# Convolution rows taken from the normalised rows through DRAM, landmark projections in halves, and no convolution step ahead of the inverse

### What is the reference?

```python
x = layernorm(dense)                       # (4, 1024, 128)
q, k, v = split(x @ qkv_w)                 # 8 heads of 64
q_l, k_l = means of q * scale, k over 32 rows each   # 32 landmarks a head
attn1 = softmax(q @ k_l.T); attn2 = softmax(q_l @ k_l.T); attn3 = softmax(q_l @ k.T)
z = attn2.T / (max(abs(attn2).sum(-1)) * max(abs(attn2).sum(-2)))   # maxima over all batches and heads
for _ in range(6):
    xz = attn2 @ z
    z = 0.25 * z @ (13 * I - xz @ (15 * I - xz @ (7 * I - xz)))
out = attn1 @ (z @ (attn3 @ v)) + depthwise_conv33(v)    # only batch 0 is used further on
enc = out @ out_w + out_b + x
```

### What does the change do?

- A DRAM tensor `normed` takes the eight normalised tiles of batch 0 as soon as they are ready. The windows xw are loaded from it, so they arrive normalised, and their own layernorm (11 windows) goes. Their loads are issued later, behind those of the taps.
- The statistics of batch b+1 are computed ahead of the landmark sums of batch b-1 and of the scaling of batch b+1; the buffers for statistics are doubled and moved.
- The projections Gq are made in two halves (even and odd heads). The second half now stands behind the transposes of x_bd and the column sums.
- `CONV_EARLY` goes from 4 to 0: all 22 convolution steps stand beside the stages of the inverse, and the table lays them out from stage 1 to stage 13 instead of 11.

```diff
+    normed_dram = nc.dram_tensor("normed", (N, D), F32)
...
+        stats, o2 = at("stats", [P, 2 * TB, 6], F32, o)
+        mv, o2 = at("mv", [P, 2 * TB, 2], F32, o2)
+        rstd, o2 = at("rstd", [P, 2 * TB], F32, o2)
...
-        CONV, CONV_EARLY = 2 * NWIN, 4
+        CONV, CONV_EARLY = 2 * NWIN, 0
...
+        def slot_of(b):
+            return slice((b % 2) * TB, (b % 2 + 1) * TB)
...
-            sp.wait_ge(s["win_zeroed"], 2)
-            sp.dma_start(xw[PAD:P, 0, :], dense[0, 0:P - PAD, :]).then_inc(s["win_loaded"], 16)
-            inner = bass.AP(dense.tensor, dense.offset + (WIN - PAD) * D, [[D, P], [WIN * D, NWIN - 2], [1, D]])
-            sp.dma_start(xw[:, 1:NWIN - 1, :], inner).then_inc(s["win_loaded"], 16)
-            last = N - ((NWIN - 1) * WIN - PAD)
-            sp.dma_start(xw[0:last, NWIN - 1, :], dense[0, N - last:N, :]).then_inc(s["win_loaded"], 16)
+            sp.wait_ge(s["Xn_ready"], TB)
+            sp.dma_start(normed_dram.ap().rearrange("(t p) d -> p t d", p=P), X[:, tiles_of(0), :]).then_inc(s["Xn_stored"], 16)
 
             sp.wait_ge(s["taps_padded"], 1)
             sp.dma_start(taps_dram[:, :], taps_pad[:]).then_inc(s["taps_moved"], 16)
             sp.wait_ge(s["taps_moved"], 32)
             sp.dma_start(band[:], bass.AP(taps_dram, 0, [[1, P], [NTAP, H], [1, WIN]]))\
                 .then_inc(s["taps_moved"], 16)
+            sp.wait_ge(s["win_zeroed"], 2)
+            sp.wait_ge(s["Xn_stored"], 16)
+            sp.dma_start(xw[PAD:P, 0, :], normed_dram[0:P - PAD, :]).then_inc(s["win_loaded"], 16)
+            inner = bass.AP(normed_dram, (WIN - PAD) * D, [[D, P], [WIN * D, NWIN - 2], [1, D]])
+            sp.dma_start(xw[:, 1:NWIN - 1, :], inner).then_inc(s["win_loaded"], 16)
+            last = N - ((NWIN - 1) * WIN - PAD)
+            sp.dma_start(xw[0:last, NWIN - 1, :], normed_dram[N - last:N, :]).then_inc(s["win_loaded"], 16)
...
-            std(B, NWIN)
             act.wait_ge(s["lscores_read"], 1)
...
+            batch_stats(0)
             for b in range(B):
                 batch_norm(b)
+                if b == 0:
+                    pad_taps()
+                if b + 1 < B:
+                    batch_stats(b + 1)
                 if b:
                     landmark_sums(b - 1)
-                else:
-                    pad_taps()
             landmark_sums(B - 1)
-
-            dve.wait_ge(s["win_loaded"], 48)
-            layernorm(lambda t: xw[:, t, :], lambda t: xw[:, t, :], NWIN, s["win_ready"])
...
-            for odd in range(2):
+            def g_step(odd):
                 r = slice(DH * odd, DH * odd + DH)
                 for k, l in enumerate((klT, qlT)):
                     for h in range(odd, H, 2):
                         m = pe.matmul(PS[:, 1, (k * H + h) * LM:(k * H + h + 1) * LM], wT[r, k, h // 2, :],
                                       l[r, h // 2, 0:LM], start=True, stop=True)
                 m.then_inc(s["g_in_psum"], 1)
...
+            g_step(0)
             pe.wait_ge(s["xbd_ready"], G)
             for g in range(G):
                 m = pe.transpose(PS[:, 0, g * P:(g + 1) * P], x_bd[:, g, :], ident[:])
             m.then_inc(s["xbdT_in_psum"], 1)
-            pe.wait_ge(s["ident_made"], 2)
             pe.wait_ge(s["A2_ready"], 1)
             pe.matmul(PS[:, 0, 256:512], blockones[:], A2[:, G:G + H, :].rearrange("p h j -> p (h j)"),
                       start=True, stop=True).then_inc(s["colsum_in_psum"], 1)
+            pe.wait_ge(s["g_in_psum"], 1)
+            g_step(1)
...
                 if n == 0:
-                    pe.wait_ge(s["win_ready"], NWIN)
+                    pe.wait_ge(s["win_loaded"], 48)
                     pe.wait_ge(s["prep_copied"], 7)
```

More of the change, by code:

```diff
@@ L185, in sandwich_kernel @@
         rows_in, o = at("rows_in", [NCOL, P], F32, o)
-        stats, o = at("stats", [P, 12, 6], F32, o)
-        mv, o = at("mv", [P, 12, 2], F32, o)
-        rstd, o = at("rstd", [P, 12], F32, o)
         w2_at = -(-o // 32) * 32
@@ L296, in sandwich_kernel @@
             small_loaded taps_padded ident_made pool_step dve_step
-            Xn_ready win_ready xT_in_psum xT_copied
+            Xn_ready Xn_stored xT_in_psum xT_copied
             lm_summed lscores_in_psum lscores_read A2_exped A2_ready
@@ L642, in _, with std @@
         def _(act):
-            def std(k, n):
-                act.wait_ge(s["var_ready"], k + 1)
-                act.activation(rstd[:, 0:n], mv[:, 0:n, 1], ACT.Sqrt, bias=eps_sb[:, 0:1]).then_inc(s["std_ready"], 1)
+            def std(b):
+                act.wait_ge(s["var_ready"], b + 1)
+                act.activation(rstd[:, slot_of(b)], mv[:, slot_of(b), 1], ACT.Sqrt, bias=eps_sb[:, 0:1]).then_inc(s["std_ready"], 1)
             act.wait_ge(s["eps_made"], 2)
-            std(0, TB)
+            std(0)
             def xT_copy(g):
@@ L656, in _ @@
             xT_copy(1)
-            std(1, TB)
+            std(1)
             for k in range(3):
@@ L668, in _ @@
                 if g == 3 or g == 5:
-                    std((g + 1) // 2, TB)
+                    std((g + 1) // 2)
                 if g == 5:
@@ L957, in pad_taps, with batch_stats @@
                 dve.tensor_copy(taps_pad[:, WIN - 1:WIN - 1 + TAPS], taps_sb[:, ::-1]).then_inc(s["taps_padded"], 1)
[L959 to L963, removed]
+            def batch_stats(b):
+                dve.wait_ge(s[f"x_loaded{b}"], 16)
+                k = (b % 2) * TB
+                for t in range(TB):
+                    ds.mark(dve.bn_stats(stats[:, k + t, :], x[:, b * TB + t, :]))
                 ds.wait()
-                for t in range(n):
-                    i = dve.bn_aggr(mv[:, t, :], stats[:, t, :])
+                for t in range(TB):
+                    i = dve.bn_aggr(mv[:, k + t, :], stats[:, k + t, :])
                 i.then_inc(s["var_ready"], 1)
[L968 to L973, removed]
-            def batch_norm(b):
-                dve.wait_ge(s[f"x_loaded{b}"], 16)
-                layernorm(lambda t: x[:, b * TB + t, :], lambda t: X[:, b * TB + t, :], TB, s["Xn_ready"])
+            def batch_norm(b):
+                k = (b % 2) * TB
+                dve.wait_ge(s["std_ready"], b + 1)
+                ds.done(dve.reciprocal(rstd[:, slot_of(b)], rstd[:, slot_of(b)]))
+                for t in range(TB):
+                    dve.tensor_scalar(X[:, b * TB + t, :], x[:, b * TB + t, :], mv[:, k + t, 0:1], rstd[:, k + t:k + t + 1],
+                                      ALU.subtract, ALU.mult).then_inc(s["Xn_ready"], 1)
             def landmark_sums(b):
@@ L981, in landmark_sums @@
                 dve.reduce_sum(lmT[:, b * LM:(b + 1) * LM],
-                               xT[:, b * N:(b + 1) * N].rearrange("p (l m) -> p l m", m=N // LM), AX)\
-                    .then_inc(s["lm_summed"], 1)
+                               xT[:, b * N:(b + 1) * N].rearrange("p (l m) -> p l m", m=N // LM), AX)                    .then_inc(s["lm_summed"], 1)
+            batch_stats(0)
             for b in range(B):
                 batch_norm(b)
+                if b == 0:
+                    pad_taps()
+                if b + 1 < B:
+                    batch_stats(b + 1)
                 if b:
                     landmark_sums(b - 1)
-                else:
-                    pad_taps()
             landmark_sums(B - 1)
-            dve.wait_ge(s["win_loaded"], 48)
-            layernorm(lambda t: xw[:, t, :], lambda t: xw[:, t, :], NWIN, s["win_ready"])
             dve.wait_ge(s["ident_made"], 4)
@@ L1467, in _ @@
             pe.wait_ge(s["prep_copied"], 10)
-            pe.wait_ge(s["prep_copied"], 5)
             for odd in range(2):
@@ L1491, in _ @@
                 m.then_inc(s["g_in_psum"], 1)
-                if not odd:
-                    pe.wait_ge(s["g_in_psum"], 1)
+            g_step(0)
             pe.wait_ge(s["xbd_ready"], G)
```

### Where does the old version spend its time?

How to read it: one execution, slowest core, us unless ns; L and a number is a source line. 1 busy time by engine, 2 the same in 40 slices (tenths; PEclk the granted TensorE clock), 3 DMA queues, 4 the chain that set the end, 5 groups by cost and what they waited for, 6 DMA issues and landing times.

```text
span 629.5 us, 13017 instructions
## 1 busy us (share of the span) xinstructions
PE 480.2 (76%) x4432; PEld 402.4 (64%) x4432; DVE 338.7 (54%) x1358; ACT 244.9 (39%) x668; POOL 212.4 (34%) x235
## 2 busy tenths in 40 slices
PE   2589899885947856248789899789998999998600
PEld 2376677344937846225787698684798977997500
DVE  4973821326892993666656445656254730147434
ACT  1424431243211200331656366256554654655402
POOL 3000000007777775005037040374076500076071
PEclk9658999995977987557789999799998999997955
DMA  8590000060000001405434256262175842684211
GB/s 244 152 282 2 1 1 1 0 267 2 4 1 3 4 2 45 125 2 184 132 122 145 72 166 179 84 192 89 30 225 167 243 128 84 190 253 138 73 52 46
DMA packets 75777, 65.04 MB, mean 103 GB/s; under 512 B 10161, under 2 KB 60602, under 8 KB 75714
## 3 DMA queue, kind: packets, MB, share of 16 engines
q1 hardware_dynamic: 52290, 47.64, 25.6%
q0 software_dynamic: 6656, 8.44, 4.7%
q10 hardware_dynamic: 16768, 8.13, 4.4%
HBM read 41.63 MB, written 22.55 MB: 102 GB/s over the span
## 4 chain that ended last, share of the span: by engine, by line
PE 54%; DVE 30%; issue 6%; ACT 5%; POOL 2%; DMA 1%; SPq 1%; POOLq 0%; ACTq 0%; DVEq 0%
PE PS L1808 10%; PE PS L1819 9%; PE PS L1780 5%; DVE oht L1134 4%; PE PS L1791 4%; DVE onehot L1154 3%; PE PS L1692 2%; PE PS L1645 2%; PE PS L1515 2%; PE PS L1563 2%; POOL yg L631 2%; DVE sh L1342 2%; DVE st L1202 2%; PE PS L1695 2%; PE PS L1745 1%
## 5 line engine op out<-in xcount | busy, mean ns | idle before, releaser
L855 ACT ACTIVATE gT<-PS,biasT 128x128 f32<-128x128 f32 x368 | 103.6, 367 | 70.9 <-PE PS L1808 70.9
L603 POOL DMA_INDIRECT gathered<-scores,idx x80 | 81.2, 1015 | 116.0 <-DMA scores<-dstage 91.9
L1808 PE MATMUL PS<-xsT,w1t 128*128 128x128 f32 x736 | 106.5, 293 | 14.9 <-issue 8.2
L1808 PEld LDWEIGHTS PS<-xsT,w1t 128*128 128x128 f32 x736 | 97.1, 206 | 19.0 <-issue 18.8
L631 POOL DMA_INDIRECT yg<-result,pos_i x64 | 60.9, 952 | 126.0 <-DMA result<-yt 68.0
L1819 PE MATMUL PS<-w,gT 128*128 x736 | 100.3, 282 | 0.5 <-ACT gT L855 0.5
L619 POOL DMA_INDIRECT sorted<-X,pos_i x64 | 64.5, 1007 | 106.4 <-DVE pos_i L1305 87.3
L1819 PEld LDWEIGHTS PS<-w,gT 128*128 128x128 f32 x736 | 93.1, 199 | 1.0 <-issue 0.9
L1332 DVE COPY yt<-PS 128x256 f32<-128x256 f32 (+1 forms) x48 | 19.7, 412 | 80.2 <-PE PS L1819 77.1
L1692 PE MATMUL PS<-qkp,oht 128*128 128x32 bf16 x1152 | 37.2, 179 | 0.0
L1325 DVE COPY xsT<-PS 128x256 f32<-128x256 f32 (+1 forms) x48 | 19.4, 408 | 31.4 <-PE PS L1799 31.1
(11 more groups left out here) (276 smaller groups left out, 754.9 us busy)
## 6 DMA issues: line engine op xcount, KB each, us to landing
w1t<-in_L_ffn_W_dram SPq DMA_DIRECT2D x92, 256.0 KB, 3.0
xs<-sorted SPq DMA_DIRECT2D x44, 128.0 KB, 3.1
result<-yt ACTq DMA_DIRECT2D x44, 128.0 KB, 2.8
scores<-dstage SPq DMA_DIRECT2D x8, 512.0 KB, 2.6
sorted<-zeros SPq DMA_DIRECT2D x2, 1472.0 KB, 12.8
x<-in_L_attn_dense_dram SPq DMA_DIRECT2D x4, 512.0 KB, 6.8
w<-in_L_ffn_W_dram SPq DMA_DIRECT2D x8, 256.0 KB
out_dram<-fin ACTq DMA_DIRECT2D x8, 256.0 KB, 2.3
```

The costliest lines, as they stand in the source:

```text
L603: pool.indirect_dma_start(gathered[:, j:j + 1], None, table, bass.IndirectOffsetOnAxis(ap=idx[:, j:j + 1], axis=0))\
L855: i = act.activation(gT[:, n % 3, f, :], PS[:, up_bank("tile", n), f * P:(f + 1) * P], ACT.Gelu, bias=biasT[:, f, n:n + 1])
L1808: m = pe.matmul(PS[:, up_bank("tile", n), f * P:(f + 1) * P], w1t[:, n % WS, f * P:(f + 1) * P], xsT[:, g % 2, n - PAIRS[g][0], :], start= ...
```

### What were the times without the change?

| | us |
|---|---|
| median of three runs | 628.57 |
| lowest and highest | 626.63, 630.61 |
| the profiled execution | 631.2 |
| its span | 629.5 |
| TensorE matmuls busy | 480.2 (76%) |
| VectorE busy | 338.7 (54%) |
| ScalarE busy | 244.9 (39%) |
| GpSimd busy | 212.4 (34%) |

### What did the forecast say?

The prediction took TensorE to set the time around the change and summed -1.1 (square roots), -4.9 (earlier start), +2.3 (low clock) and +2.6 (convolution) to -1.1 us: 627.4 us, range 623.5 to 631.5.

### What happened to the run time?

The edit cost 0.59% of the run time.

| | median us | lowest, highest | runs |
|---|---|---|---|
| before | 628.57 | 625.16, 630.61 | 11 |
| changed | 631.64 | 630.56, 635.83 | 11 |

The ratio changed to before is 1.0059, with a 95% interval of 1.0033 to 1.0084. The change costs about 3 us. The profiled execution of the changed kernel took 631.51 us (span 629.8), close to its median. The profiled execution of the kernel before took 631.2 us (span 629.5), which is 2.6 us above the median of that kernel. So the two spans, 0.3 us apart, show how the work moved but not the size of the loss.

A forecast was written before the change was run, and what follows sets the result against it.

The forecast's parts named there:

- the square roots: Second layernorm: ScalarE's square root overlaps work for two of four batches, bringing the landmark sums forward by about 1.1 us.
- the new gap of 0.9 us: Ahead of the inverse: both copies of Gq are now waited for, a gap of about 0.9 us.
- the inverse starts 4.9 us earlier: Start of the inverse: about 49.0 instead of 53.95 us, so the move looks worth 4.9 us.
- 2.6 us of convolution at the high clock: Inverse: eight convolution matmuls moved into stages where TensorE is already the limit cost 2.6 us.
- 2.3 us of low clock: Start of the inverse: with the clock rising near 53.5 us, its first 4.5 us run at half speed, +2.3 us.
- The rival: Ahead of the inverse: gap keeps TensorE at 0.50 another ten microseconds, time about 632.5 us; no separate chance given.
- rows by way of DRAM are hidden: Convolution windows: rows by way of DRAM should be hidden, as the convolution wants them only near 50 us.
- the later clock dips may shift by a few microseconds either way: Pair picking and experts: later clock dips may shift by a few microseconds either way.

### Why was the prediction wrong?

The prediction said 627.4 us, a gain of 1.1 us, from 623.5 to 631.5; measured were 631.64 us against 628.57, a loss of about 3 us.

**The main cause of the loss** is that the work ahead of the experts came out about half a microsecond longer instead of 1.1 us shorter (0.50 us at the end of the pair picking, in the one pair of traces with the same clock), and that the experts, whose code the change does not touch, answer to such a shift with longer stretches at 1.2 GHz. After idle time (TensorE busy for 2.3 of 3.4 us) the granted clock falls to 0.50. In the three traces built on the kernel before without a delay it is low for 3.4 us at 360 to 365 us, and in the changed kernel for 6.8 us there and for 10.2 us on end at 400 us. The two forms go with where the work stands against the drop: in eight traces the short form has a drop 57.91 to 58.08 us behind the first expert tile, the long one 57.53 to 57.75 us. A delay of 0.53 us, put into the kernel before behind the pair picking and nothing else, took it from 628.55 to 631.59 us, with the drops of the changed kernel. Taking 0.47 us off the same chain of the changed kernel brought it to 629.83 us (it was 631.64 us), with the drops of the kernel before near 360 and 400 us. From the first expert tile to the end the changed kernel took 327.7 us in the trace. The kernel before, whose profiled execution took 2.6 us more than its median, took 326.7; the kernels with only the DRAM rows and with only the convolution moved took 325.9 each. So 1 to 2 us of the 3 us lie behind the first expert tile. The rest is the longer head and, in part, not placed.

**The sum itself** counts the square roots twice. It takes 1.1 us for them and 4.9 us for an inverse that starts at 49.0 instead of 53.95 us. But without its convolution TensorE's work ahead of the inverse ended at 49.20 us in the kernel before, and the new gap of 0.9 us makes that 50.1 us: 49.0 us is reached only with the 1.1 us already taken off. Counted once, the terms are -1.1, -3.8, +2.3 and +2.6, which is no gain at all, about 628.6 us.

In what follows "at equal clock" compares the changed kernel with that delayed kernel before, ahead of its delay: in their two traces the clock changes at the same moments to 0.1 us, where the profiled execution of the kernel before had its clock rise a microsecond later.

**Step: the square roots of ScalarE come off the chain of two batches, and the landmark sums end 1.1 us earlier.** This is the term that was mis-sized. In the changed kernel only the last batch gained. From the start of the scaling of batch 1 to that of batch 3 it took 11.81 us, before 12.21, so 0.40 us. Counting batches from 0, for batch 2 VectorE waited 0.48 us for the square root all the same, since it stands in ScalarE's queue behind two copies of xT:

```profile
21.27 1.29 ACT L659 COPY xT<-PS 128x512 f32<-128x512 f32 x2
22.46 0.30 ACT L652 ACTIVATE rstd<-mv,eps_sb 128x8 f32<-128x8 f32 x1
22.79 0.20 DVE L977 RECIPROCAL rstd<-rstd 128x8 f32<-128x8 f32 x1 [0.48 <-ACT rstd L652]
```

(This is the timeline of the changed kernel.) And in this execution the taps of the convolution came later: VectorE went on behind them at 13.84 us, in the delayed kernel at 13.52 us. That is in part chance, as the unchanged head had 13.52 and 13.75 us in its two traces. At equal clock the landmark sums ended at 33.37 against 33.46 us: 0.1 us gained, and 0.4 us if the taps had come at the same time, not 1.1.

**Step: the inverse starts 4.9 us earlier.** Against the profiled kernel before it does (49.03 and 53.95 us). At equal clock it is 3.9 us (49.03 and 52.96), the 3.8 us that the terms give when the square roots are counted once, and the 0.1 us that these gained. The first matmuls of the inverse in the changed kernel, and in the delayed kernel before:

```profile
49.03 1.22 PE L1579 MATMUL PS<-z,xT_bd 128*128 128x128 f32 x4 [0.74 <-ACT Gq L696]
```

```profile
52.96 0.61 PE L1579 MATMUL PS<-z,xT_bd 128*128 128x128 f32 x4
```

(The chain of waits counts the second one from 53.12 us, where the last convolution matmul ahead of it ends.)

**Step: this is given back as 2.6 us of convolution at the high clock and 2.3 us of low clock.** Right in kind and nearly in size. At equal clock the stretch from the first matmul of the inverse to the first transpose behind the convolution (L1536, at 88.32 and at 87.95 us) is 39.3 us instead of 35.0, which is 4.3 us. Eight matmuls at 1.29 us for four are 2.6; from 49.0 to the rise at 52.4 us TensorE ran at half speed, which is 1.7. The start is 3.9 us earlier, so the move loses 0.4. With only the early steps put back the changed kernel took 630.79 us instead of 631.64, a difference that is not clear of the noise.

**Step: the gap of 0.9 us ahead of the inverse, and as a rival that it keeps the clock low for ten microseconds more.** The gap was 0.74 us and the clock rose at 52.4 us, as in the kernel before at equal clock, which has no gap. The rival did not come to pass in this trace. But the rise is not at one moment for one head: in the trace of the changed kernel with the advance, whose head and gap of 0.74 us are the same, it came at 54.2 us, and with the early steps put back, where there is no gap, at about 54 us by the weight loads (0.34 us at 53.7, 0.19 us at 54.3). So a gap of 0.74 us is not what decides. A gap of 2.68 us was seen when only the convolution was moved: weight loads took 0.34 us until beyond 56.4 us, and the kernel took 633.70 us, 5 us more than before. The splitting of the projections, which keeps TensorE at work there, is what makes the gap of the changed kernel a short one: with the projections whole ahead of the column sums the gap was 2.7 us and it took 633.83 us.

The Trainium skill, "TensorE: Matmul & The Clock Gate", section "What's actually happening", says that "the default state is throttled, and activity releases the throttle". The traces agree: in the changed kernel the clock rose at 52.4 us, behind 19 us of work in which TensorE's longest gap was 0.74 us, and it rose later than 56.4 us where 2.68 us of idle time came between.

**Step: rows by way of DRAM are hidden.** No wait for them shows: the last is issued at 18.10 us, they take 4.0 to 5.2 us to land, and they are wanted at 55.5. But this part alone took the kernel before from 628.76 to 630.01 us, ratio 1.0023 (1.0003 to 1.0043). Why is open. Its trace has the clock low for 20.5 us on end in the pair picking, where the seven others have 17.1 us. It was not told apart whether the store shifts the work by tenths of a microsecond, as the delay did, or whether addresses do it.

**Step: the later clock dips may shift by a few microseconds either way.** This was put at nothing in the sum, as noise around zero, and it is the step that failed by most. It had a direction: of the eleven runs of each kernel all of the changed one took over 630.5 us, and none of the one before over 630.7 us. It was probably the larger part of what happened: in the traces 1 to 2 us of the 3.

What stays open: why the work in the changed kernel stands later against the clock in nearly every execution. The traces of one execution of each kernel agree on it, the three built on the changed kernel against the three built on the kernel before, and the two kernels with a delay and an advance moved it, but three of twelve executions of the delayed kernel took under 628 us, so the moments of the clock are not the same in each.

### What carries over to other kernels?

Work moved out of the front of a stage that one engine fills is not gained: count what it costs where it goes and what the engine's clock does in the time that it gives up. Here 3.9 us of earlier start bought 4.3 us of longer stage. When terms are added up, ask of each whether a start time in the same sum already holds it. Before a change of one microsecond is believed, measure what a plain delay of half a microsecond at that place costs; if it costs several times itself, the rest of the kernel is at an edge, and small differences belong to that, not to the change. And an overlap with another engine's operation is only there if that operation is not queued behind others.

### What did the runs show of the hardware?

- A delay of 0.53 us cost 3.0 us, and an advance of 0.47 us gained 1.8 us. It goes by the clock after idle time of TensorE: where the work stands 0.2 to 0.6 us later against the drop, the low stretch near 360 us lasts 6.8 us instead of 3.4, and TensorE, busy throughout, does 17 to 18 matmuls instead of 32 in the second half of it.
- The record of the granted clock can be wrong: with 1.00 in it, weight loads of 128x128 float32 took 0.34 us, which is what they took at 0.50; behind the rise they took 0.19 us. It then also spoils the mean (0.878 for an execution of 633.94 us, 0.856 for one of 631.51 us). The Trainium skill, "TensorE: Matmul & The Clock Gate", section "Seeing it yourself", calls such events in profiles "observed to be unreliable" on trn2; the trace of the changed kernel with its early steps put back agrees.
